# Gates and raw values of the first expert chunk brought in earlier, through shared buffers

### Which function is being tuned?

```python
# attention: 16 heads of 64, 512 queries and 1024 keys per batch, 4 batches
attn = jnp.clip(jnp.einsum('bhnd,bhsd->bhns', q, k) * scale, -11.0, 11.0)
out = jnp.einsum('bhns,bhsd->bhnd', jax.nn.softmax(attn, axis=-1), v)
x = x + out.transpose(0, 2, 1, 3).reshape(b, n, INNER) @ Wo + bo
# experts: 16, hidden 128, on the layer-normed x
sel = jax.nn.sigmoid(jnp.einsum('bsd,ed->bse', xn, expert_sel))
scores = jax.nn.relu(jnp.einsum('bsd,edh->bseh', xn, keys))
x = x + jnp.einsum('bseh,ehv,bse->bsv', scores, values, sel)
```

### What was edited?

The gates' two buffers of the expert phase become the ring of probabilities of attention, and the raw values of lots 1 and 2 go to one of attention's value buffers, lot 3 to the key buffer `k32`. So the values are issued in pairs 30 and 31 and the first two quarters of gates (eight experts) at the end of pair 31, each as soon as its buffer is free. In the expert phase the queue begins with the rows of chunk 1, then the turn of the last denominators; PE turns chunk 1 directly from `yT` and no longer from a copy; the store and spread of the last inverse stand behind the load of the third quarter of gates. The remainders of the values move from GpSimd to VectorE, after the gates of experts 0, 2, 4 and 6 (before: GpSimd, after experts 0, 3, 6, 9). In the last pair the remainder of the last keys, the scaling of pair 30 and the first sum of p_sum are put elsewhere in VectorE's order.

```diff
-        probs = [sb(f"probs{i}", [P, 2, NQ]) for i in range(RING)]
+        probs = [sh.wide_a[i // 2][:, i % 2 * 2 * NQ:(i % 2 + 1) * 2 * NQ].rearrange("p (h n) -> p h n", h=2)
+                 for i in range(RING)]
...
                 if n == NPAIR - 2:
                     sp.wait_ge(k_roped, NPAIR + 1)
                     load_keys(2)
                     load_keys(3)
+                    sp.wait_ge(pv_done, STEPS * n)
+                    for lot in (1, 2):
+                        sp.dma_start(sh.values_a[:, (lot - 1) * 4 * D:lot * 4 * D].rearrange("p (e d) -> p e d", d=D),
+                                     values[4 * lot:4 * lot + 4, :, :].rearrange("e h d -> h e d")
+                                     ).then_inc(sh.first_values[lot], DMA)
...
+            sp.wait_ge(k_split, NPAIR + 1)
+            sp.dma_start(k32[:].rearrange("p (e d) -> p e d", d=D),
+                         values[12:16, :, :].rearrange("e h d -> h e d")).then_inc(sh.first_values[3], DMA)
             sp.wait_ge(sh.gate_stored, DMA)
-            sp.wait_ge(k_split, NPAIR + 1)
-            sp.dma_start(k32[:], sel_dram[0, 0:2, :].rearrange("e n -> (e n)").partition_broadcast(P)
-                         ).then_inc(sh.first_gates, DMA)
+            for q in range(2):
+                sp.wait_ge(pv_done, STEPS * NPAIR - 2 + 2 * q)
+                sp.wait_ge(summed_up, MACROS * NPAIR - 1 + q)
+                sp.dma_start(sh.wide_a[q][:], sel_dram[0, 4 * q:4 * q + 4, :].rearrange("e n -> (e n)").partition_broadcast(P)
+                             ).then_inc(sh.first_gates[q], DMA)
...
+                    last = n == NPAIR - 1
+                    if last and m == 3:
+                        split_keys(3)
                     clip(n, 2 * m)
+                    if last and m == 3:
+                        scale_o(dve, sh, n - 1)
                     clip(n, 2 * m + 1)
...
                     if m == 2:
+                        if last:
+                            sum_quad(n, 0)
...
                     if m == 3:
-                        if n > 0:
+                        if n > 0 and not last:
                             scale_o(dve, sh, n - 1)
-                        sum_quad(n, 0)
+                        if not last:
+                            sum_quad(n, 0)
...
             split_o(dve, sh, NPAIR - 2, 0)
-            split_keys(3)
...
-            load_gates(0, 0, 0)
-            sp.dma_start(y_tile[:], yT[:, :, 512:1024]).then_inc(y_copied, DMA)
-            turn_den(sp, sh, NPAIR - 1)
             sp.dma_start(x2[:, PER:2 * PER, :],
                          x[512:1024, :].rearrange("(t p) d -> p t d", p=P)).then_inc(x1_loaded, DMA)
-            load_gates(0, 1, 1)
-
-            for lot in range(1, 4):
-                if lot == 3:
-
-                    store_inv(sp, sh, inv_dram, NPAIR - 1)
-                    spread_inv(sp, sh, inv_dram, NPAIR - 1)
-                    sp.wait_ge(val_split, 1)
-                sp.dma_start(values_of(lot),
-                             values[4 * lot:4 * lot + 4, :, :].rearrange("e h d -> h e d")
-                             ).then_inc(val_loaded[lot - 1], DMA)
+            turn_den(sp, sh, NPAIR - 1)
+            sp.dma_start(y_tile[:], yT[:, :, 1024:1536]).then_inc(y_copied, DMA)
             sp.dma_start(x2[:, 0:PER, :], sh.x2_head[:]).then_inc(x_moved, DMA)
...
                 load_gates(c, 2, 0)
+                if first:
+                    store_inv(sp, sh, inv_dram, NPAIR - 1)
+                    spread_inv(sp, sh, inv_dram, NPAIR - 1)
                 load_gates(c, 3, 1)
...
-                                wait(pe, y_copied, DMA * (c + 1))
+                                wait(pe, y_copied, DMA * c)
...
-                            turn_y(y_tile, a // 2 * P)
+                            turn_y(yT if first else y_tile, (512 if first else 0) + a // 2 * P)
...
+            def split_values(lot):
+                dve.wait_ge(val_hi_done, lot + 1)
+                dve.tensor_tensor(lot_part(val_lo, lot), values_of(lot), lot_part(val_hi, lot),
+                                  ALU.subtract).then_inc(val_split, 1)
...
                     gate_h(c, e)
+                    if first and e % 2 == 0 and e < 8:
+                        split_values(e // 2)
```

More of the change, by code:

```diff
@@ L109, in shared_state @@
     sh.w_raw = sb("w_raw", [P, 4 * D])
+    sh.wide_a = [sb(f"wide_a{i}", [P, 4 * NQ]) for i in range(2)]
+    sh.values_a = sb("values_a", [P, STEPS * DUO])
     sh.job_ps = [st.enter_context(nc.psum_tensor(f"job_ps{i}", [P, 512], F32)) for i in range(2)]
@@ L133, in shared_state @@
     sh.key_split = sem("key_split")
-    sh.first_gates = sem("first_gates")
-    sh.first_values = sem("first_values")
+    sh.first_gates = [sem(f"first_gates{i}") for i in range(2)]
+    sh.first_values = [sem(f"first_values{i}") for i in range(4)]
     return sh
@@ L316, in attention_phase @@
         sh.o_lo = [sb("o_lo0", [P, NQ], F32R), sh.o_lo1]
-        v_sb = [sb(f"v_sb{i}", [P, STEPS * DUO]) for i in range(2)]
+        v_sb = [sh.values_a, sb("v_sb1", [P, STEPS * DUO])]
         ones = sb("ones", [P, QUAD])
-        probs = [sb(f"probs{i}", [P, 2, NQ]) for i in range(RING)]
+        probs = [sh.wide_a[i // 2][:, i % 2 * 2 * NQ:(i % 2 + 1) * 2 * NQ].rearrange("p (h n) -> p h n", h=2)
+                 for i in range(RING)]
         p_sum = [sb(f"p_sum{i}", [P, 2, NQ]) for i in range(MACROS)]
@@ L583, in iteration @@
                     sp.dma_start(w_raw[:].rearrange("p (e d) -> p e d", d=D),
-                                 values[0:4, :, :].rearrange("e h d -> h e d")).then_inc(sh.first_values, DMA)
+                                 values[0:4, :, :].rearrange("e h d -> h e d")).then_inc(sh.first_values[0], DMA)
                 if n == 29:
@@ L1388, in ffn_phase @@
         y_tile = sb("y_tile", [P, 2, 512])
-        val_raw = sb("val_raw", [P, 8, D])
         val_hi = sb("val_hi", [P, EXPERTS, D], F32R)
@@ L1399, in ffn_phase @@
         x_n = [sb(f"x_n2{i}", [P, D]) for i in range(2)]
-        sel_all = [sb(f"sel_all{i}", [P, GROUP * 512]) for i in range(2)]
+        sel_all = sh.wide_a
         act32 = [sb(f"act32{i}", [P, 512]) for i in range(ARING)]
@@ L1416, in ffn_phase @@
         y_copied = sem("y_copied")
-        val_loaded = [sem(f"val_loaded{i}") for i in range(3)]
         val_hi_done = sem("val_hi_done")
@@ L1450, in values_of @@
         def values_of(lot):
-            if lot in (0, 3):
-                return sh.w_raw[:].rearrange("p (e d) -> p e d", d=D)
-            return val_raw[:, 4 * lot - 4:4 * lot, :]
+            t = (sh.w_raw[:], sh.values_a[:, 0:4 * D], sh.values_a[:, 4 * D:8 * D], sh.k32[:])[lot]
+            return t.rearrange("p (e d) -> p e d", d=D)
         block = st.enter_context(nc.Block())
@@ L1501, in chunk @@
                 load_gates(c, 2, 0)
+                if first:
+                    store_inv(sp, sh, inv_dram, NPAIR - 1)
+                    spread_inv(sp, sh, inv_dram, NPAIR - 1)
                 load_gates(c, 3, 1)
                 if not last:
-                    if copy:
+                    if copy and not first:
                         copy_y(c + 2)
@@ L1535, in invert_std @@
                 pool.tensor_tensor(rstd[slot][:], var_eps[slot][:], power[:], ALU.pow).then_inc(rstd_ready, 1)
[L1537 to L1540, removed]
             def split_act(g, e):
@@ L1553, in chunk @@
                         invert_std(PER * c + a // 2, a // 2 % 2)
-                    if first and e % 3 == 0 and e < 12:
-                        split_values(e // 3)
             chunk(0, first=True)
@@ L1685, in round_values @@
             def round_values(lot):
-                act.wait_ge(sh.first_values if lot == 0 else val_loaded[lot - 1], DMA)
+                act.wait_ge(sh.first_values[lot], DMA)
                 act.copy(lot_part(val_hi, lot), values_of(lot)).then_inc(val_hi_done, 1)
@@ L1704, in chunk @@
                         evac_out(c - 1)
-                    if first and e % 3 == 0 and e < 12:
-                        round_values(e // 3)
+                    if first and e % 2 == 0 and e < 8:
+                        round_values(e // 2)
                     a = e - (FIRST_SHIFT if first else 0)
@@ L1767, in gate_h @@
                 q = e // GROUP
[L1768 to L1773, removed]
+                if e % GROUP == 0:
+                    if isinstance(c, int) and c == 0 and q < 2:
+                        dve.wait_ge(sh.first_gates[q], DMA)
+                    else:
+                        wait(dve, sel_loaded[q % 2], DMA * (2 * c + q // 2))
                 wait(dve, act_split, g - ARING + 1)
                 at = (e % GROUP) * 512
-                gates = sh.k32 if first_two else sel_all[q % 2]
+                gates = sel_all[q % 2]
                 dve.scalar_tensor_tensor(out=act32[e % ARING][:], in0=h_ps[e % ARING][:], scalar=0.0,
```

### What does the profiler show before the change?

How to read it: one execution, slowest core, us unless ns; L and a number is a source line. 1 busy time by engine, 2 the same in 40 slices (tenths; PEclk the granted TensorE clock), 3 DMA queues, 4 the chain that set the end, 5 groups by cost and what they waited for, 6 DMA issues and landing times. The chain is left out here.

```text
span 1054.4 us, 15279 instructions
## 1 busy us (share of the span) xinstructions
PE 994.2 (94%) x5336; PEld 611.8 (58%) x5336; DVE 820.1 (78%) x1235; ACT 514.7 (49%) x759; POOL 263.4 (25%) x245
## 2 busy tenths in 40 slices
PE   4599999999999999999999999999998888999998
PEld 3455555555555555555555555555553366888886
DVE  5499988999999999999889988998899754545422
ACT  5465555555556556555555555555554422222221
POOL 5443423111112121111211000321000164445443
PEclk9899999999999999999999999999999889999999
DMA  6344323332323322223322234232223163332321
GB/s 171 117 138 126 104 82 106 96 91 66 91 78 112 93 72 86 72 89 87 97 67 81 61 89 114 91 90 82 61 62 101 46 209 137 121 121 83 122 95 40
DMA packets 69369, 101.39 MB, mean 96 GB/s; under 512 B 22000, under 2 KB 44784, under 8 KB 67248
## 3 DMA queue, kind: packets, MB, share of 16 engines
q1 hardware_dynamic: 69296, 100.46, 31.4%
HBM read 70.54 MB, written 10.75 MB: 77 GB/s over the span
## 5 line engine op out<-in xcount | busy, mean ns | idle before, releaser
L1016 ACT ACTIVATE probs<-score_ps 128x1024 f32<-128x1024 f32 x256 | 249.2, 1029 | 147.9 <-PE score_ps L829 147.8
L842 PE MATMUL o_ps<-probs,v_sb 128*64 128x512 f32 x1024 | 247.7, 605 | 0.0
L1222 DVE TENSOR_SCALAR probs<-probs 128x1024 f32<-128x1024 f32 x256 | 181.4, 739 | 75.8 <-ACT probs L1016 75.8
L1231 DVE TENSOR_TENSOR p_sum<-probs 128x1024 f32<-128x1024 f32 x128 | 161.7, 1264 | 2.3
L842 PEld LDWEIGHTS o_ps<-probs,v_sb 128*64 128x64 f32 x1024 | 62.2, 136 | 112.1 <-issue 93.3
L1777 DVE SCALAR_TENSOR_TENSOR act<-h_ps,sel_all 128x512 f32<-128x512 f32 x62 | 42.8, 690 | 101.1 <-PE h_ps L142 90.3
L829 PE MATMUL score_ps<-q_hi,k_hi 64*128 64x512 f32 x512 | 115.2, 446 | 1.1 <-DVE k_lo L1201 0.8
L829 PEld LDWEIGHTS score_ps<-q_hi,k_hi 64*128 64x128 f32 x512 | 48.2, 184 | 111.4 <-issue 98.0
L1693 ACT CAST act_hi<-act 128x512 fp32r<-128x512 f32 x64 | 39.6, 620 | 143.2 <-DVE act L1777 143.2
L1545 POOL TENSOR_TENSOR act_lo<-act,act_hi 128x512 fp32r<-128x512 f32 x64 | 82.5, 1290 | 102.8 <-ACT act_hi L1693 102.8
L829 PE MATMUL score_ps<-q_hi,k_lo 64*128 64x512 f32 x512 | 101.7, 393 | 0.0
(11 more groups left out here) (197 smaller groups left out, 1950.0 us busy)
## 6 DMA issues: line engine op xcount, KB each, us to landing
sel_all<-sel_dram SPq DMA_DIRECT2D x16, 1024.0 KB, 4.8
k_swap<-k SPq DMA_DIRECT2D x124, 128.0 KB, 2.3
w_hi<-packs_hi SPq DMA_DIRECT2D x26, 384.0 KB, 4.0
w_lo<-packs_lo SPq DMA_DIRECT2D x26, 384.0 KB, 4.5
den<-inv_dram SPq DMA_DIRECT2D x64, 128.0 KB, 2.9
ctx_raw<-ctx SPq DMA_DIRECT2D x24, 128.0 KB, 2.3
packs_hi<-w_hi SPq DMA_DIRECT2D x8, 384.0 KB, 3.3
packs_lo<-w_lo SPq DMA_DIRECT2D x8, 384.0 KB, 3.6
```

Of the source, the lines that this page charges most:

```text
L842: mm = pe.matmul(o_ps[DH * h:DH * h + DH, :], v_sb[n // 2 % 2][:, at:at + DH], probs[s % RING][:, h, :], start=(s == 0), stop=(s == STEPS ...
L1016: act.activation(probs[s % RING][:], score_ps[s % 2][:], ACT.Exp, scale=DH ** -0.5).then_inc(exp_done, 1)
L1222: dve.tensor_scalar(probs[s % RING][:], probs[s % RING][:], CLIP_HI, CLIP_LO, ALU.min, ALU.max).then_inc(clipped, 1)
L1231: dve.tensor_tensor(p_sum[m][:], first, second, ALU.add).then_inc(summed_up, 1)
```

### How long did it take before?

| what | value |
|---|---|
| median of three | 1051.62 us (1050.04 to 1054.57) |
| profiled execution, its own time | 1056.22 us |
| its span | 1054.4 us |
| busy: PE, DVE, ACT, POOL | 994.2, 820.1, 514.7, 263.4 us |
| DVE gate of one expert, L1777 | 690 ns |
| POOL remainder of one activation, L1545 | 1290 ns |
| POOL remainder of one lot of values, L1539, at 859.18 us | 2.40 us |
| DVE remainder of one lot of keys (same shape), L1303 | 1.22 us |
| DVE sum over two macros, L1237 | 1224 ns |

### Did it help?

Run time went down by 1.1%.

The kernel took 1040.22 us (median of four, 1040.09 to 1040.49), against 1052.09 us before (1050.04 to 1054.57): 11.9 us less, a ratio of 0.9892 with a 95% interval of 0.9877 to 0.9907. (The 1051.62 us of the table of before is the median of the first three of these four executions.) The scatter shrank as well: the executions of after lie within 0.4 us, those of before within 4.5 us.

A forecast was written before the change was run, and what follows sets the result against it. TensorE was taken to bound the expert phase, except in chunk 0. Waits 9.3 us less 1.5 returning, plus clock 6.7 less 3 staying, gave 11.5 us, last pair at most 0.5; taken as 11: 1040.6 us, range 1037 to 1046.

The forecast's parts named there:

- That the time is lost in chunk 0 of the experts and comes back there: Expert phase: TensorE is never idle from chunk 1 on; chunk 0 is the exception, where the change acts, losing about 15.6 us.
- That 15.6 us are lost there (8.9 us idle, 6.7 us by the clock): Four windows in chunk 0: TensorE idle 3.96, 0, 1.91 and 3.03 us; clock of 0.72 to 0.91 costs 6.7 us.
- That 4.5 us of this would stay or come back (1.5 us of waits, 3 us of clock): 1.5 us of waits return at first x_n and last inverse's spread; 3 us of clock stay, from gaps ending attention.
- 9.3 us of named waits: TensorE's turns in chunk 0: 2.9 us for the copy of yT, 6.4 us at turns of x for VectorE.
- That the largest wait, 4.5 us, is VectorE's before the gate of expert 8, for a quarter of gates issued late: Turns of x waited 4.5 us because VectorE stood 6.8 us; the third quarter could be issued some 15 us earlier.
- That GpSimd's remainders belong on VectorE, which has room: Chunk 0: GpSimd's remainder cost 1.9 us; VectorE fits four of about 1.2 us over eight experts, the first three tight.
- That the order of the last pair gives at most 0.5 us: End of attention: reordering the last pair gives at most 0.5 us beyond the 11.5 us sum.
- That transfers in the last pairs would delay the spread of pair 30's inverse (the way to a slower kernel): End of attention: VectorE stands before the last clips, gaps outgrow chunk 0's gain, ending near 1058 us; slower by over 0.5%: 0.04.

### Why was the prediction right, and where some of its steps missed?

The time was forecast at 1040.6 us and came to 1040.22 us, but that closeness is in part luck: two large terms were wrong by about the same amount, and they enter the sum with opposite signs. By step:

- **That the time is lost in chunk 0 of the experts and comes back there: right.** From the first turn of chunk 1 to the end, before and after take 150.2 and 150.3 us (TensorE is never idle there until the last 14.4 us, which hold 4.8 and 4.9 us of idle time). Chunk 0 went from 58.0 us (a second trace of the unchanged kernel) to 47.3 us.
- **That 15.6 us are lost there (8.9 us idle, 6.7 us by the clock): over-sized.** The profiled execution took 1056.22 us by its own time, 4.1 us over the median, and much of the excess was in these windows. They also leave out 870 to 880 us, with 1.46 us more of idle time. A second trace, at 1051.90 us, has in the same windows 3.78 + 0 + 4.44 + 0.19 = 8.4 us of idle time and 10.00 x 0.17 + 5.56 x 0.32 = 3.5 us of low clock, 11.9 us together, and almost nothing from 870 to 880 us (0.03 us idle). The execution's own time stood beside the median and should have warned.
- **That 4.5 us of this would stay or come back (1.5 us of waits, 3 us of clock): over-sized.** The changed kernel is idle 1.33 us in the windows and its clock is 1.00 in each. So the two errors nearly cancel: the forecast's sum was 9.3 us of named waits and 6.7 us of clock, less 4.5, which is 11.5 us; what came is 11.9 - 1.3 = 10.6 us in chunk 0, and about 1 us more from the order of the last pair.
- **That the largest wait, 4.5 us, is VectorE's before the gate of expert 8, for a quarter of gates issued late: a reading of one execution.** In the second trace the late quarter costs VectorE 0.7 us and TensorE nothing. TensorE waits 4.4 us at the rows, on a chain that starts with the values: lots issued at 848.5 us landed 8.5 to 9.3 us later, ScalarE stood 8.0 us before rounding them, and GpSimd, which took 2.37 us for the remainder, gave its rstd late. With the third quarter of gates alone moved ahead in the kernel of before, 1.9 us were won (interval of the ratio 0.9963 to 0.9996), where this step would have had at least 4.5.
- **That GpSimd's remainders belong on VectorE, which has room: right.** With them back on GpSimd the changed kernel took 1.8 us more. The 1.9 us that TensorE waited at the rows for this reason in the first trace had a second part that the step did not name: VectorE's own normalization of the rows took 1.35 us in place of 0.41, beside a GpSimd operation begun 0.06 us earlier.
- **That the order of the last pair gives at most 0.5 us: under-sized.** With it put back the changed kernel took 2.8 us more (1043.01 against 1040.22 us), though 0.8 us of that lay ahead of the moved operations in its trace. The order itself is worth 1.0 us: from the store of pair 30's inverse to the turn of the last sums the old order takes 11.2 us in each of its four traces, the new one 10.25 us in three of its four. (In the fourth, with the remainders on GpSimd, it takes 11.5 us, with TensorE at low clock for a part of it.) Another 1.2 to 1.3 us hang on the clock of the projection behind it, at 0.63 us a matmul in place of 0.40: it was low in two of the four traces with the old order and in none of the four with the new. I had priced the moved operations and had not followed VectorE's order behind its last clip, where two sums, the scaling, the remainder of o and the keys stood in line before the projection.
- **That transfers in the last pairs would delay the spread of pair 30's inverse (the way to a slower kernel): did not occur.** The DMA share from 830 to 840 us rose to 0.83, and the scaling ran at 832.7 us without a wait.

**The main cause of the 11.9 us** is that no engine shows a wait for a transfer in chunk 0 any more, so TensorE is idle 1.3 us there in place of 8.4 and keeps its full clock. This needed two things at once: the values gone from chunk 0, and the third quarter of gates ahead of the wait for the inverse in the one issue queue. With the values alone issued in chunk 0 again, 5.7 us are lost (1045.92 us; 4.7 of them in chunk 0 of its trace). With the queue's order alone put back, 6.6 us are lost (1046.85 us; 6.7 in chunk 0). The order alone, applied to the kernel before, gives 1.9 us, and its interval reaches down to 0.4 us (chunk 0 of its trace is 0.3 us shorter than in the second trace of before); all the rest without the order gives 4.6 us (1046.85 against 1051.40 us in its own comparison); both give 11.9. So about 5 us, give or take 3 by the three intervals, exist only when both are done. The traces show why: in the kernel before TensorE is held at the rows by the late values, so that late gates cost little; once the values are there in time, expert 8 is due near 862 us and the quarter that lands at 868 us is the next wait. The losses put back one by one, with the 1.8 us of GpSimd and the 2.8 us of the last pair, add up to 16.9 us, more than the whole, as they would for two limits that hide each other. How the rest divides between the earlier first two quarters of gates and the dropped copy of yT (2.7 to 2.9 us of wait in the two traces of before) was not tried by itself, and no kernel had these two things alone.

On the clock: where it fell in chunk 0, TensorE had waited just before. In the unchanged kernel it is 0.83 from 850 us (second trace) after a wait of 2.7 us; in the changed kernel with the queue's order put back, 0.83 from 870 us around the wait of 5.0 us. In the changed kernel it is 1.00 from 840 us on through chunk 0, with waits of 1.1 us or less, and it stayed at 1.00 with the remainders on GpSimd, over waits of 1.0 and 1.4 us. The waits of 1.9 to 5.0 us before the turns (of the rows or of y) were each followed by 1 to 3 us lost at 1.2 GHz in place of 2.4 (busy time of the window times the missing share of the clock).

### What carries over to other kernels?

Compare the profiled execution's own time with the median before sizing a wait from it; if it lies away from the median, the largest wait may belong to that execution alone. In a phase fed by one in-order queue, ask what holds each transfer (the bytes ahead of it, and any wait standing ahead of it) and what an engine's own order holds behind the operation that needs it: undoing one of two such limits may show little until both are gone. Buffers of the phase that ends are the place for the first data of the next, and the end of a phase is worth reading operation by operation on the engine that closes it.

### What did the runs show of the hardware?

A small addition on VectorE can be held for the whole of a GpSimd operation. The sum of 128x8 denominators takes 159 ns as a median of 32, but in the profile of before (timeline of VectorE and GpSimd) it took fifteen times that:

```profile
859.18 2.40 POOL L1539 TENSOR_TENSOR val_lo<-val_raw,val_hi 128x1024 fp32r<-128x1024 f32 x1
859.23 2.38 DVE L170 TENSOR_TENSOR inv_rows<-den_rows 128x8 f32<-128x8 f32 x1
```

It began 0.05 us behind GpSimd's remainder and ended with it. It also held the issue queue, in which the store of the inverse waits for it: the store went out at 861.87 us, against 860.26 us in the second trace of the unchanged kernel, where this sum took 0.23 us. In the changed kernel, where the remainders are on VectorE, the sum takes 0.15 us:

```profile
854.17 0.15 DVE L175 TENSOR_TENSOR inv_rows<-den_rows 128x8 f32<-128x8 f32 x1
```

The other way round, GpSimd's remainder of an activation at 846.66 us, begun beside VectorE's remainder of a lot (846.09 us, 1.49 us long in place of 1.22), took 2.06 us in place of 1.29. The sum of the pair before, at 823.7 us beside a GpSimd operation of 3.22 us, takes 2.35 us in both kernels. The Trainium skill, page "SBUF — State Buffer", section "Who interferes with whom", says that a VectorE instruction with two inputs in SBUF contends with a GpSimd instruction that reads SBUF, and that the one issued second waits for the whole of the first; the traces agree, with 2.38 us against 0.16.

The normalization of a row tile is held in the same way. It takes 0.41 us by itself; with the remainders back on GpSimd, begun 0.07 us behind a GpSimd operation, it took 1.34 us:

```profile
850.94 1.26 POOL L1557 TENSOR_TENSOR act_lo<-act,act_hi 128x512 fp32r<-128x512 f32 x1
851.01 1.34 DVE L1762 TENSOR_SCALAR x_n<-x,mv,rstd 128x256 f32<-128x256 f32 x1 [2.55 <-POOL rstd L1547]
```

TensorE waited 1.37 us for this tile, and 0.93 us of that is the longer normalization. The same 1.34 to 1.35 us stand in front of TensorE's wait at the rows in all three traces of kernels with the order of work of before (863.38 us in the first). How much of the 1.8 us of the run with the remainders on GpSimd is due to this was not isolated by a run.
